# Second layer norm and image transposes moved into the experts of layer 0, group by group, on one Trainium2 core

## Chip, cores, metric

One core of a Trainium2 chip runs the whole program. Its five engines run streams of their own and meet only at semaphores: TensorE (PE: matmuls and transposes into the eight PSUM banks), VectorE (DVE), ScalarE (ACT), GpSimd (POOL) and SyncE (SP, which issues transfers). The metric is device time in microseconds, as median of several executions; less is better.

## What is computed

Two blocks, each a mixer and a mixture of experts, work on one image of 128 channels and 48 × 48 pixels, which the experts see as 2304 tokens of 128 values. What matters here is the end of the experts of layer 0 and the start of the second mixer:

```python
# experts (both layers): every expert on every token, weighted by the gate
for e in range(8):
    h = gelu(tokens @ w1[e] + b1[e])
    out = out + combine[:, e:e+1] * (h @ w2[e] + b2[e])
...
x = x + conv_mixer(layer_norm_over_channels(x))
# conv mixer: four depthwise 3x3 convolutions of its input, with batch norm and
u, v = relu(bn(dwconv0(h))), relu(bn(dwconv1(h)))
Dx, Dy = sigmoid(bn(dwconv2(h))), sigmoid(bn(dwconv3(h)))
# then ten steps that use u, v, Dx, Dy and the input f
h = h + 0.2 * (Dx*h_xx + Dy*h_yy + u*h_x + v*h_y + f)
```

## The kernel before

All orders are written out by hand: each engine's block lists its instructions, and `wait_ge` on counting semaphores ties them together. An engine that waits holds up all that is behind it in its list. There is no scheduler.

**Layout.** `X` and `XN` hold tokens on partitions, in 18 tiles of 128 tokens; `fpad` and `fstack` hold the image with channels on partitions and a border. Going from one to the other takes TensorE transposes into PSUM and copies out of it. There are six groups of three tiles (`G`, an eighth-row band of 8 image rows each) for norms, transposes and the convolution, and five groups (`MG`) of three or four tiles, 462 or 460 tokens, for the experts.

**Experts (`moe_pe`, `moe_act`, `moe_dve`, `moe_pool`).** A *unit* u is one expert on one group: u = 8g + e, 40 units a layer. On TensorE a unit is: `spread(u+3)` (the gate weights of a later unit, one bf16 matmul), `up(u+10)` (three f32r matmuls), `down(u)` (three f32r matmuls on split operands, or one plain f32 matmul where `whole(u)` holds: the first 3 and last 7 units; the first of a group has the b2 matmul ahead). ScalarE does GELU of unit u+10 and `high(u+2)`, the rounded part of the split; VectorE multiplies by the gate (`gate(u)`); the low part of the split (`low`) is VectorE's at every fourth unit and POOL's otherwise (L309). When a group's eighth `down` is done, ScalarE evacuates the sum (`evac`, at u % 8 = 1 of the next group), TensorE transposes it back to tokens (`back`, u % 8 = 2), VectorE adds it to `X` (`add_out`, u % 8 = 4) and takes its statistics (`stat`, u % 8 = 6).

**Between the experts and the time steps.** After the last group: statistics of all 18 tiles, square root on ScalarE (its table loaded for it), scale and shift of 18 tiles shared by VectorE (12) and ScalarE (6), TensorE transposes group by group (`group_to_ch(2, g)`, with `keep_warm`, matmuls that keep the engine active and whose result is unused), and ScalarE copies each group out three times: the two 64-partition halves of `fstack` in rounded form, and `fpad`. VectorE makes the low parts of the halves (`low_f`). TensorE then runs the convolution from `fstack`, 288 matmuls: `uv(g)` (36 for a group, all nine taps of u and v) and `dxy(g)` for groups 2 to 5 (16 or 20: the first four or five taps of Dx and Dy). VectorE does the remaining taps of Dx and Dy in three chunks of two groups (`convolve`, 18, 10 and 8 operations), starting chunks 1 and 2 from what TensorE did, which ScalarE copies over (`xtaps_out(g)`; `dxy(4)` and `dxy(5)` reuse the banks of `dxy(2)` and `dxy(3)`, and wait for that copy, `xtap_ready`). ScalarE also brings u and v out (`uv_out`), makes `fdhi` (rounded input), the first state `hA`, and the rounded weights of layer 1, `whi`. Then VectorE joins the coefficients and the steps start.

Of the kernel before, what the change touches and what calls it, by code (L numbers as in the profile page):

```python
# [17 lines left out]
P = 128  # L18
T = N // P
GT = 3  # L20
# [3 lines left out]
E = 8  # L24
# [27 lines left out]
SPLIT = 2  # L52


def program(nc, x_d, wq_d, wv_d, bqv_d, dft_d, syn_d, ident_d, identb_d, sel_d, rout_d, w_d, b1_d, b2_d, pick_d,
# [5 lines left out]
    with ctx:  # L61
# [50 lines left out]
        warm = sb("warm", [P, 16])  # L112

# [77 lines left out]
        pd_mul, pd_sum, pd_h = sem("pd_mul"), sem("pd_sum"), sem("pd_h")  # L191
        o_ready, otr_done, x3_ready = sem("o_ready"), sem("otr_done"), sem("x3_ready")
# [38 lines left out]
        def whole(u):  # L231
            return u < 3 or u >= UNITS - 7

        def on_dve(u):
            return not whole(u) and u % 4 == 3

        def on_pool(u):
            return not whole(u) and u % 4 != 3

        def rank(kind, u):  # L240
            return sum(kind(k) for k in range(u + 1))

        def split(u):
            return not whole(u)
# [45 lines left out]
        def _(pool):  # L290
# [4 lines left out]

            def residual(l):
                pool.wait_ge(ln_dve, G * (2 * l + 2))
                pool.wait_ge(ln_act, G * (2 * l + 2))
                for t in (slice(0, T // 2), slice(T // 2, T)):
                    nc.gpsimd.dma_start(flat(X[:, t, :]), flat(XN[:, t, :]), accum_op=ADD).then_inc(moe[l]["res_done"], 16)  # L300

            def moe_pool(l):
                m = moe[l]
                residual(l)
                for u in range(UNITS):
                    if on_pool(u):
                        w = width(u // E)
                        pool.wait_ge(m["hi_ready"], rank(split, u))
                        nc.gpsimd.tensor_tensor(hlo[:, u % 4, 0:w], hs[:, u % 4, 0:w],  # L309
                                                hhi[:, u % 4, 0:w].bitcast(f32), SUB).then_inc(m["lo_pool"], 1)  # L310

            nc.gpsimd.memset(warm[:, 0:1], 1.0).then_inc(warm_set, 1)
            nc.gpsimd.memset(ones[:, :], 1.0)
            for e in range(E):
# [74 lines left out]
        def _(act):  # L389
            loads = []  # L390

            def std(li):
                act.wait_ge(ln_var, li + 1)
# [11 lines left out]
            def evac_ct(li, g):  # L405
                act.wait_ge(tr_done, G * li + g + 1)
                b, src = g % 2, B[g % 2][:, 0:GN]
                if li == 2:
                    rows = slice(1 + GR * g, 1 + GR * (g + 1))
                    for h in range(2):  # L410
                        nc.scalar.copy(fstack[h][half(h), rows, 1:1 + W], bimg(b)[half(h)])
                    nc.scalar.copy(fpad[:, rows, 1:1 + W], bimg(b)).then_inc(ct_ready, 1)
                elif li == 0:
# [6 lines left out]
            def to_ch(li):  # L420
                act.wait_ge(ln_fac, li + 1)
# [6 lines left out]
            def split_weights(l):  # L428
# [3 lines left out]
                nc.scalar.copy(whi[:, :, :, :], wraw[:, :, :, :]).then_inc(whi_ready, 1)  # L432

            def moe_act(l):
# [34 lines left out]
                for u in range(UNITS):  # L469
# [3 lines left out]
                    if u + SPLIT < UNITS and split(u + SPLIT):  # L473
# [53 lines left out]

            def uv_out(g):
                for h in range(2):
                    k = 2 * g + h  # L530
                    act.wait_ge(cpe_done, k + 1)
                    for j, buf in enumerate((a_xp, a_ym)):
                        last = nc.scalar.activation(buf[half(h), gcol(g)], B[4 + k % 4][half(j), 0:GN], ACT.Relu,
                                                    bias=bbi[half(j), h:h + 1], scale=bsc[half(j), h:h + 1])
                    last.then_inc(uv_ready, 1)
# [20 lines left out]
            uv_out(0)  # L556
# [3 lines left out]
            uv_out(1)  # L560
# [44 lines left out]
        def _(dve):  # L605
# [22 lines left out]
            def norm(li, eps):  # L628
# [8 lines left out]
                dve.wait_ge(ln_std, li + 1)  # L637
# [80 lines left out]

            def moe_dve(l):
# [12 lines left out]
                def low(u):  # L732
                    w = width(u // E)
                    dve.wait_ge(m["hi_ready"], rank(split, u))
# [10 lines left out]
                def stat(g):  # L745
                    dve.wait_ge(m["x_out"], g + 1)
                    for t in range(mtiles(g).start, mtiles(g).stop):
                        last = nc.vector.bn_stats(stats[:, t, :], X[:, t, :])
                    return last
# [3 lines left out]
                for u in range(UNITS):  # L753
                    gate(u)
                    if u >= 1 and on_dve(u - 1):
                        low(u - 1)
                    if u > E and u % E == 4:
                        add_out(u // E - 1)
                    if u > E and u % E == 6 and l == 0:
                        stat(u // E - 1)  # L760
                add_out(MG - 1)
                if l == 0:
                    link(stat(MG - 1))
# [81 lines left out]
            norm(2, 1e-6)  # L845

            def low_f(g):
                rows = slice(1 + GR * g, 1 + GR * (g + 1))
                dve.wait_ge(ct_ready, 2 * G + g + 1)
                for h in range(2):  # L850
                    last = tt(fstack[h][half(1 - h), rows, 1:1 + W], fpad[half(h), rows, 1:1 + W],
                              fstack[h][half(h), rows, 1:1 + W].bitcast(f32), SUB)
                last.then_inc(flo_ready, 1)

            def convolve(c, first, end):
                def tap(j, k):
                    return win(fpad, CR * c, CR, k // 3 - 1, k % 3 - 1), cw[:, TAPS * j + k:TAPS * j + k + 1]

# [475 lines left out]
```

## Time and profile before

| | us |
|---|---|
| median of three runs (434.91 to 435.05) | 434.96 |
| the profiled execution | 437.64 |
| its span | 435.8 |
| PE busy in the span | 416.6 (96%) |
| DVE busy | 342.7 (79%) |
| ACT busy | 217.1 (50%) |
| POOL busy | 134.8 (31%) |

Busy times of engines overlap, and the share over the whole span mixes stages with different limits. The chain that ended last is 80% TensorE, 9% VectorE, 6% ScalarE. The experts of layer 0 run from 66 to 135 us, the second norm and its transposes to 149, the convolution to 199, the ten steps to 349, and the experts of layer 1 after that.

### The profile page before, as it was taken

The page shows a single profiled execution, that of the slowest core. Times are in us where ns is not written, and L with a number is a line of the kernel's source. Part 1 is how long each engine was busy: PE and PEld are TensorE (multiplying, and loading weights), DVE is VectorE, ACT ScalarE, POOL GpSimd, SP SyncE. Part 2 cuts the span into 40 slices and gives each one's busy share as a digit, 9 for nine tenths or more (in the row PEclk, how much of TensorE's full clock was granted, in tenths as well). Part 3 has the DMA queues.
Part 4 walks back from the last instruction along what each step waited for, and adds up shares of the span by engine and source line. Part 5 has one row for each costly group of instructions (what it writes and reads, how often), then busy time and mean ns, then how long its engine had stood idle before and what let it go on. Part 6 is the DMA issues. An engine that isn't in the chain of part 4 may idle for free.

```text
span 435.8 us, 5930 instructions
## 1 busy us (share of the span) xinstructions
PE 416.6 (96%) x2104; PEld 315.8 (72%) x2104; DVE 342.7 (79%) x594; ACT 217.1 (50%) x524; POOL 134.8 (31%) x146
## 2 busy tenths in 40 slices
PE   5999999999999999998999999999999998999996
PEld 5876997677766899997756666666666696677763
DVE  5885957565566899997999999999999788554553
ACT  2646076677743999572123322232223368577660
POOL 5609610255540000002133233322332501155550
PEclk9999977999999999999999999999999999999999
DMA  8400023000002000003667788777977505000001
GB/s 260 129 2 1 2 51 60 0 2 0 0 2 97 2 0 2 0 2 59 110 125 134 137 162 144 132 129 136 179 129 129 106 0 111 0 2 18 26 18 48
DMA packets 14415, 28.79 MB, mean 66 GB/s; under 512 B 1892, under 2 KB 6959, under 8 KB 14071
## 3 DMA queue, kind: packets, MB, share of 16 engines
q0 software_dynamic: 7776, 22.02, 27.8%
q1 hardware_dynamic: 6092, 6.24, 4.7%
q8 instruction: 15, 0.25, 0.2%
q10 hardware_dynamic: 522, 0.21, 0.2%
q14 instruction: 10, 0.08, 0.1%
HBM read 5.26 MB, written 1.18 MB: 15 GB/s over the span
## 4 chain that ended last, share of the span: by engine, by line
PE 80%; DVE 9%; ACT 6%; issue 2%; DMA 1%; POOL 1%; ACTq 0%; DVEq 0%
PE B L1194 24%; PE B L1151 10%; PE B L970 8%; PE B L973 6%; PE B L975 5%; PE B L974 5%; PE B L1041 4%; PE B L1019 3%; DVE prod L918 3%; PE B L1202 2%; PE B L1201 2%; PE B L1087 2%; PE B L1001 2%; PE B L985 2%; ACT hg L449 1%
## 5 line engine op out<-in xcount | busy, mean ns | idle before, releaser
L1194 PE MATMUL B<-prod,ident 128*128 128x384 f32 x240 | 84.7, 491 | 2.0 <-DVE prod L918 1.8
L367 POOL DMA_DIRECT2D prod<-prod x40 | 33.9, 848 | 149.4 <-DVE prod L918 141.5
L309 POOL TENSOR_TENSOR hlo<-hs,hhi 128x460 fp32r<-128x460 f32 (+1 forms) x44 | 52.3, 1190 | 73.5 <-ACT hhi L455 73.5
L730 DVE TENSOR_TENSOR hs<-hg,B 128x460 f32<-128x460 f32 (+1 forms) x80 | 49.1, 631 | 26.6 <-PE B L1019 26.4
L449 ACT ACTIVATE hg<-B,b 128x460 f32<-128x460 f32 (+1 forms) x80 | 51.4, 645 | 35.1 <-PE B L975 29.0
L1194 PEld LDWEIGHTS B<-prod,ident 128*128 128x128 f32 x240 | 43.9, 189 | 32.5 <-DVE prod L918 8.2
L970 PE MATMUL B<-ident 128*128 128x128 f32 x384 | 51.2, 287 | 4.6 <-DMA ident<-ident_in 4.6
L1151 PE MATMUL B<-fstack,taps 128*128 128x384 f32 x288 | 52.9, 344 | 0.0
L1151 PEld LDWEIGHTS B<-fstack,taps 128*128 128x128 f32 x288 | 52.0, 188 | 0.0
L970 PEld LDWEIGHTS B<-ident 128*128 128x128 f32 x384 | 47.8, 200 | 4.9 <-DMA ident<-ident_in 4.6
L918 DVE TENSOR_TENSOR prod<-hA,stepc 128x2304 f32<-128x2304 f32 (+1 forms) x20 | 42.5, 2155 | 4.8 <-issue 3.8
L918 DVE TENSOR_TENSOR prod<-hB,stepc 128x2304 f32<-128x2304 f32 (+1 forms) x20 | 42.5, 2155 | 0.9
L973 PE MATMUL B<-chi,whi 128*128 128x460 f32 (+1 forms) x80 | 41.7, 521 | 0.4 <-ACT hg L449 0.2
L455 ACT CAST hhi<-hs 128x460 fp32r<-128x460 f32 (+1 forms) x60 | 34.0, 570 | 0.0
L975 PE MATMUL B<-chi,wlo 128*128 128x460 f32 (+1 forms) x80 | 30.4, 380 | 0.0
L974 PE MATMUL B<-clo,whi 128*128 128x460 f32 (+1 forms) x80 | 30.2, 378 | 0.0
L1019 PE MATMUL B<-combT,sel 72*128 72x460 bf16 (+1 forms) x80 | 28.8, 368 | 0.8 <-DVE hs L730 0.8
L1194 PE MATMUL B<-XN,ident 128*128 128x384 f32 x80 | 29.1, 486 | 0.0
L578 ACT COPY hB<-B 128x8 f32<-128x8 f32 x30 | 5.2, 174 | 47.9 <-PE B L1194 47.6
L1201 PE MATMUL B<-fdhi,identr 128*128 128x384 f32 x60 | 25.6, 427 | 0.0
L973 PE MATMUL B<-hhi,whi 128*128 128x460 f32 (+1 forms) x60 | 24.4, 407 | 0.5 <-POOL hlo L309 0.5
L578 ACT COPY hA<-B 128x8 f32<-128x8 f32 x24 | 4.1, 173 | 41.0 <-PE B L1194 40.8
(189 smaller groups left out, 774.6 us busy)
## 6 DMA issues: line engine op xcount, KB each, us to landing
prod<-prod POOLq DMA_DIRECT2D x40, 384.0 KB, 4.2
XN<-XN POOLq DMA_DIRECT2D x10, 384.0 KB, 4.5
X<-XN POOLq DMA_DIRECT2D x4, 576.0 KB, 6.5
wraw<-w_in SPq DMA_DIRECT2D x2, 1024.0 KB, 8.5
X<-x_in SPq DMA_DIRECT2D x6, 192.0 KB, 4.2
dft<-dft_in SPq DMA_DIRECT2D x1, 850.5 KB
out<-X SPq DMA_DIRECT2D x3, 256.0 KB, 2.3
syn<-syn_in SPq DMA_DIRECT2D x1, 567.0 KB
```

Of the source, the lines that this page charges most:

```text
L309: nc.gpsimd.tensor_tensor(hlo[:, u % 4, 0:w], hs[:, u % 4, 0:w], hhi[:, u % 4, 0:w].bitcast(f32), SUB).then_inc(m["lo_pool"], 1)
L449: nc.scalar.activation(hg[:, u % AHEAD, 0:w], B[4 + u % 2][:, 0:w], ACT.Gelu, bias=b1[:, l, u % E:u % E + 1]).then_inc(m["gelu_done"], 1)
L730: tt(hs[:, u % 4, 0:w], hg[:, u % AHEAD, 0:w], sbank(u)[:, 0:w], MUL).then_inc(m["hs_ready"], 1)
L918: return tt(out, state, co, MUL)
L970: mmul(B[b][:, 0:P], ident[:, :], ident[:, :], start=True, stop=True)
L973: mmul(out, ahi, bhi, start=start, stop=False)
L974: mmul(out, ahi, blo, start=False, stop=False)
L975: return mmul(out, alo, bhi, start=False, stop=stop)
L1019: mmul(sbank(u)[:, 0:width(u // E)], sel[:, u % E, :], combT[:, mcol(u // E)], start=True, stop=True).then_inc(m["spread_done"], 1)
L1151: last = mmul(bimg(bank), taps[:, h, k, first + q, :], src, start=(q == 0 and k == 0), stop=(q == n - 1 and k == 1))
L1194: ins = mmul(B[g][:, 0:GN], ident[:, :], pslot(c, k)[:, h:h + GN], start=False, stop=last)
L1201: mmul(B[g][:, 0:GN], identr[:, :], fdhi[:, gcol(g)], start=True, stop=False)
```

## The change

- The statistics of a group are turned into mean and variance as soon as they are there (`spread_of`, VectorE), and the reciprocal standard deviation is a power of −0.5 on POOL (`rstd`), so ScalarE needs no square-root table here. VectorE then normalises the group's tiles (`normal`, now all 18 tiles), TensorE transposes three of them into bank 0 (`to_state`), VectorE copies `fpad` (`state_copy`), ScalarE the two halves (`state_halves`), VectorE makes the low parts (`low_f`). For groups 0 to 2 each of these has a unit inside the loop of layer 0; the rest follows the loop.
- `back(g)` waits for `state_halves(g−1)` and `state_copy(g−1)` too, since they read the bank that it writes.
- `evac` moves from u % 8 = 1 to 0, `back` from 2 to 1, `add_out` from 4 to 5, in both layers.
- In layer 0, units 15, 23 and 31 become `whole` (one f32 matmul, no split).
- After the loop: three taps of `uv(0)`, the last `back`, the rest of `uv(0)`, the last two `to_state`, then `uv(1)`, then `dxy`. The warm-up matmuls between the experts and the convolution are gone; those at the very start are 24 instead of 32.
- On ScalarE `uv_out(0)` moves ahead of `fdhi`, and `uv_out(1)` ahead of `xtaps_out(2)`.
- VectorE's first four tap operations stand ahead of the last group's addition.

```diff
-        def whole(u):
-            return u < 3 or u >= UNITS - 7
+        def whole(l, u):
+            return u < 3 or u >= UNITS - 7 or (l == 0 and u > E and u % E == 7)
...
+            def rstd(g):
+                t = mtiles(g)
+                pool.wait_ge(ln2_var, g + 1)
+                nc.gpsimd.tensor_tensor(lnt[:, 7, t], lnt[:, 4, t], minus_half[:, 0:t.stop - t.start],
+                                        ALU.pow).then_inc(ln2_rstd, 1)
...
+                    if l == 0 and u > E and u % E == 7:
+                        rstd(u // E - 1)
...
-                    if u % E == 1 and u > E:
+                    if u % E == 0 and u:
                         evac(u // E - 1)
+                    if l == 0 and u >= 2 * E and u % E == 0:
+                        state_halves(u // E - 2)
+                if l == 0:
+                    state_halves(MG - 2)
                 evac(MG - 1)
+                if l == 0:
+                    state_halves(4)
+                    state_halves(5)
...
-            load_table(ACT.Sqrt)
-            std(2)
-            act.wait_ge(pads_done, 1)
-            to_ch(2)
...
             load_table(ACT.Sigmoid)
-            act.wait_ge(ct_ready, 3 * G)
+            uv_out(0)
+            act.wait_ge(fpd_ready, G)
...
-            uv_out(0)
+            uv_out(1)
             xtaps_out(2)
             xtaps_out(3)
             dxy_out(0)
-            uv_out(1)
...
+                    if l == 0 and u >= 2 * E:
+                        if u % E == 0:
+                            normal(u // E - 2)
+                        if u % E == 2:
+                            state_copy(u // E - 2)
+                        if u % E == 4:
+                            low_f(u // E - 2)
+                if l == 0:
+                    normal(MG - 2)
+                    state_copy(MG - 2)
+                    low_f(MG - 2)
+                    convolve(0, 0, 2)
                 add_out(MG - 1)
...
+            def back(l, g):
+                m = moe[l]
+                pe.wait_ge(m["acc_ready"], g + 1)
+                if g:
+                    pe.wait_ge(m["x_out"], g)
+                if l == 0 and g:
+                    pe.wait_ge(fst_ready, g)
+                    pe.wait_ge(fpd_ready, g)
...
+            def to_state(j):
+                pe.wait_ge(ln2_x, min(j + 1, MG))
+                for k in range(GT):
+                    last = tr(btile(j // 5, k), XN[:, GT * j + k, :], ident[:, :])
+                last.then_inc(ftr_done, 1)
...
                     down(u)
+                    if l == 0 and u > E and u % E == 6:
+                        to_state(u // E - 1)
...
-            keep_warm(32)
+            keep_warm(24)
...
-            pe.wait_ge(ct_ready, 3 * G)
+            to_state(4)
+            to_state(5)
+            uv(1)
+            pe.wait_ge(fst_ready, G)
+            pe.wait_ge(fpd_ready, G)
             dxy(2)
             dxy(3)
-            uv(1)
             dxy(4)
```

TensorE in the convolution, before: the last half of `uv(0)` is over, and the rows are those of `dxy(2)`'s second half and `dxy(3)` (eights), `uv(1)` (18 and 18) and the first half of `dxy(4)`.

```order
L1151 MATMUL B<-fstack,taps 128x384 [waits flo_ready]
L1151 MATMUL B<-fstack,taps 128x384 x7
L1151 MATMUL B<-fstack,taps 128x384 [waits flo_ready]
L1151 MATMUL B<-fstack,taps 128x384 x7
L1151 MATMUL B<-fstack,taps 128x384 [waits flo_ready]
L1151 MATMUL B<-fstack,taps 128x384 x17
L1151 MATMUL B<-fstack,taps 128x384 [waits flo_ready]
L1151 MATMUL B<-fstack,taps 128x384 x17
L1151 MATMUL B<-fstack,taps 128x384 [waits flo_ready,xtap_ready]
L1151 MATMUL B<-fstack,taps 128x384 x9
```

The same place after the change: the second half of `uv(1)`, then `dxy(2)` and `dxy(3)` (four eights), then the first half of `dxy(4)`.

```order
L1218 MATMUL B<-fstack,taps 128x384 [waits flo_ready]
L1218 MATMUL B<-fstack,taps 128x384 x17
L1218 MATMUL B<-fstack,taps 128x384 [waits flo_ready,fpd_ready,fst_ready]
L1218 MATMUL B<-fstack,taps 128x384 x7
L1218 MATMUL B<-fstack,taps 128x384 [waits flo_ready]
L1218 MATMUL B<-fstack,taps 128x384 x7
L1218 MATMUL B<-fstack,taps 128x384 [waits flo_ready]
L1218 MATMUL B<-fstack,taps 128x384 x7
L1218 MATMUL B<-fstack,taps 128x384 [waits flo_ready]
L1218 MATMUL B<-fstack,taps 128x384 x7
L1218 MATMUL B<-fstack,taps 128x384 [waits flo_ready,xtap_ready]
L1218 MATMUL B<-fstack,taps 128x384 x9
```

`uv(1)` no longer lies between `dxy(3)` and `dxy(4)`; the matmul that waits for `xtap_ready` follows `dxy(3)` at once.

ScalarE between its last halves and the first `xtaps_out`, before (`stepc` and `XN` from `B` under L541 are `xtaps_out`, L533 is `uv_out`):

```order
L398 ACT_TABLE_LOAD
L398 ACTIVATE warm<-warm 128x1
L517 ACTIVATE fdhi<-fpad 128x384 [waits ct_ready]
L517 ACTIVATE fdhi<-fpad 128x384 x5
L524 COPY hA<-fpad 128x48x48
L524 COPY hA<-fpad 128x48 x4
L432 CAST whi<-wraw 128x2048 [waits x_out0,ld_w]
L533 ACTIVATE stepc<-B,bnt 64x384 [waits cpe_done]
L533 ACTIVATE stepc<-B,bnt 64x384
L533 ACTIVATE stepc<-B,bnt 64x384 [waits cpe_done]
L533 ACTIVATE stepc<-B,bnt 64x384
L541 COPY stepc<-B 64x384 [waits xtap_done]
```

After the change, the end of that stretch (`uv_out` is L541 here and `xtaps_out` L564; `uv_out(0)`, four rows like the L541 ones below, stands directly behind the table load):

```order
L549 ACTIVATE fdhi<-fpad 128x384 [waits fpd_ready]
L549 ACTIVATE fdhi<-fpad 128x384 x5
L556 COPY hA<-fpad 128x48x48
L556 COPY hA<-fpad 128x48 x4
L442 CAST whi<-wraw 128x2048 [waits x_out0,ld_w]
L541 ACTIVATE stepc<-B,bnt 64x384 [waits cpe_done]
L541 ACTIVATE stepc<-B,bnt 64x384
L541 ACTIVATE stepc<-B,bnt 64x384 [waits cpe_done]
L541 ACTIVATE stepc<-B,bnt 64x384
L564 COPY stepc<-B 64x384 [waits xtap_done]
```

Two `uv_out` instead of one stand ahead of the first `xtaps_out`, one on each side of `fdhi`, `hA` and `whi`.

## Rows read from the trace of the kernel before

**Rows 1.** Timeline of TensorE in the experts: start us, us, engine, line, operation.

```profile
91.55 0.37 PE L1019 MATMUL B<-combT,sel 72*128 72x462 bf16 x1
...
93.01 0.37 PE L1019 MATMUL B<-combT,sel 72*128 72x462 bf16 x1
...
93.63 0.37 PE L975 MATMUL B<-chi,wlo 128*128 128x460 f32 x1
94.25 0.55 PE L1058 MATMUL B<-ident,CT 128*128 128x128 f32 x3 [0.24 <-ACT CT L459]
```

**Rows 2.** Chain of waits that ended last: start us, us, what.

```profile
19.50 4.91 PE B L970 x44
...
66.07 0.58 PE B L973
66.66 0.39 PE B L974
...
78.72 0.78 PE B L1041 x2
...
135.33 0.55 ACT CT L459
...
192.45 2.81 DVE fdlo L904 x6
```

**Rows 3.** Timeline of TensorE in the convolution.

```profile
148.69 50.26 PE L1151 MATMUL B<-fstack,taps 128*128 128x384 f32 x276
```

**Rows 4.** Timeline of TensorE at the start.

```profile
4.60 9.21 PE L970 MATMUL B<-ident 128*128 128x128 f32 x64 [4.60 <-DMA ident<-ident_in]
```

**Rows 5.** Timeline of VectorE at the start.

```profile
10.35 3.16 DVE L642 TENSOR_SCALAR XN<-X,lnt 128x128 f32<-128x128 f32 x12
```

**Rows 6.** Timeline of ScalarE in the experts and in the second norm's transposes.

```profile
92.64 0.64 ACT L449 ACTIVATE hg<-B,b 128x460 f32<-128x460 f32 x1 [0.55 <-PE B L975]
...
93.64 0.55 ACT L459 COPY CT<-B 128x462 f32<-128x462 f32 x1
...
141.19 0.96 ACT L411 CAST fstack<-B 64x384 fp32r<-64x384 f32 x2 [0.32 <-PE B L985]
```

**Rows 7.** Groups of POOL's instructions by line: busy us, mean ns, idle before.

```profile
L309 POOL TENSOR_TENSOR hlo<-hs,hhi 128x460 fp32r<-128x460 f32 x26 | 30.9, 1188 | 24.1 <-ACT hhi L455 24.1
...
L349 POOL TENSOR_TENSOR cstlo<-par,csthi 128x56 fp32r<-128x56 f32 x1 | 0.3, 303 | 0.0
```

**Rows 8.** Timeline of VectorE, second norm to second chunk of taps.

```profile
138.25 0.19 DVE L630 TENSOR_TENSOR lnt<-stats 128x18 f32<-128x18 f32 x1
...
138.97 0.18 DVE L635 SCALAR_TENSOR_TENSOR lnt<-lnt 128x18 f32<-128x18 f32 x1
...
143.01 1.12 DVE L851 TENSOR_TENSOR fstack<-fpad,fstack 64x384 fp32r<-64x384 f32 x2
...
147.30 0.62 DVE L867 TENSOR_SCALAR XN<-fpad,par 128x768 f32<-128x768 f32 x1
...
153.94 1.02 DVE L867 SCALAR_TENSOR_TENSOR XN<-fpad,par,XN 128x768 f32<-128x768 f32 x1
...
166.96 1.00 DVE L867 SCALAR_TENSOR_TENSOR XN<-fpad,par,XN 128x768 f32<-128x768 f32 x1
```

**Rows 9.** Timeline of ScalarE from its last halves to the first `xtaps_out`.

```profile
150.95 1.28 ACT L398 ACT_TABLE_LOAD   x1
...
152.36 2.58 ACT L517 ACTIVATE fdhi<-fpad 128x384 fp32r<-128x384 f32 x6
...
159.29 2.72 ACT L533 ACTIVATE stepc<-B,bnt 64x384 f32<-64x384 f32 x4
162.03 0.47 ACT L541 COPY stepc<-B 64x384 f32<-64x384 f32 x1
```

**Rows 10.** Busy us by engine (with counts), granted TensorE clock, DMA, GB/s, by stretch.

```profile
59.50:60.00 0.50, 0.50 (x4) 0.50 (x4) 0.05 (x1) 0.50 (x3) 0.00 (x0) 0.59 0.00 0
...
69.50:70.00 0.50, 0.50 (x3) 0.48 (x3) 0.50 (x6) 0.23 (x1) 0.00 (x0) 0.67 0.00 0
```

More of the change, by code:

```diff
@@ L229, in btile, with on_dve, on_pool, rank @@
             return B[b][:, P * k:P * (k + 1)]
-        def whole(u):
-            return u < 3 or u >= UNITS - 7
[L234 to L244, printed above, removed]
+        def whole(l, u):
+            return u < 3 or u >= UNITS - 7 or (l == 0 and u > E and u % E == 7)
+        def on_dve(l, u):
+            return not whole(l, u) and u % 4 == 3
+        def on_pool(l, u):
+            return not whole(l, u) and u % 4 != 3
+        def rank(kind, l, u):
+            return sum(kind(l, k) for k in range(u + 1))
+        def split(l, u):
+            return not whole(l, u)
         def mcol(g):
@@ L405, in evac_ct @@
             def evac_ct(li, g):
[L406 to L413, printed above, removed]
+                act.wait_ge(tr_done, G * NTH[li] + g + 1)
+                src = B[g % 2][:, 0:GN]
+                if li == 0:
                     nc.scalar.activation(absx[:, gcol(g)], src, ACT.Abs)
@@ L432, in split_weights, with state_halves @@
                 nc.scalar.copy(whi[:, :, :, :], wraw[:, :, :, :]).then_inc(whi_ready, 1)
+            def state_halves(j):
+                act.wait_ge(fpd_ready, j + 1)
+                if j == 0:
+                    act.wait_ge(pads_done, 1)
+                rows = slice(1 + GR * j, 1 + GR * (j + 1))
+                for h in range(2):
+                    last = nc.scalar.copy(fstack[h][half(h), rows, 1:1 + W], bimg(j // 5)[half(h)])
+                last.then_inc(fst_ready, 1)
             def moe_act(l):
@@ L526, in _ @@
             split_weights(1)
[L528 to L535, printed above, removed]
             def xtaps_out(g):
@@ L717, in route, with spread_of, normal, state_copy @@
                     part_to(2, 7)(t).then_inc(comb_ready, 1)
+            def spread_of(g):
+                t = mtiles(g)
+                me, qe, mo, qo = (stats[:, t, k] for k in (1, 2, 4, 5))
+                dve.wait_ge(dve_step, chain[0])
+                tt(lnt[:, 0, t], me, mo, ADD)
+                tt(lnt[:, 1, t], me, mo, SUB)
+                link(tt(lnt[:, 2, t], qe, qo, ADD))
+                ts(lnt[:, 2, t], lnt[:, 2, t], 1.0 / C, 1e-6, MUL, ADD)
+                link(tt(lnt[:, 3, t], lnt[:, 1, t], lnt[:, 1, t], MUL))
+                stt(lnt[:, 4, t], lnt[:, 3, t], 0.25, lnt[:, 2, t], MUL, ADD).then_inc(ln2_var, 1)
+                mark(ts(lnt[:, 6, t], lnt[:, 0, t], 0.5, None, MUL))
+            def normal(g):
+                dve.wait_ge(dve_step, chain[0])
+                dve.wait_ge(ln2_rstd, g + 1)
+                for t in range(mtiles(g).start, mtiles(g).stop):
+                    last = ts(XN[:, t, :], X[:, t, :], lnt[:, 6, t:t + 1], lnt[:, 7, t:t + 1], SUB, MUL)
+                last.then_inc(ln2_x, 1)
+            def state_copy(j):
+                rows = slice(1 + GR * j, 1 + GR * (j + 1))
+                dve.wait_ge(ftr_done, j + 1)
+                nc.vector.tensor_copy(fpad[:, rows, 1:1 + W], bimg(j // 5)).then_inc(fpd_ready, 1)
+            def low_f(g):
+                rows = slice(1 + GR * g, 1 + GR * (g + 1))
+                dve.wait_ge(fst_ready, g + 1)
+                dve.wait_ge(fpd_ready, g + 1)
+                for h in range(2):
+                    last = tt(fstack[h][half(1 - h), rows, 1:1 + W], fpad[half(h), rows, 1:1 + W],
+                              fstack[h][half(h), rows, 1:1 + W].bitcast(f32), SUB)
+                last.then_inc(flo_ready, 1)
             def moe_dve(l):
@@ L844, in _ @@
             moe_dve(0)
[L845 to L859, printed above, removed]
-                dx, dy = img(a_c[:, ccol(c)]), img(dyt[:, ccol(c)])
-                if first and first == XT[c]:
-                    dve.wait_ge(xtap_ready, 2 * c)
-                for k in range(first, end):
-                    for j, acc in ((3, dy), (2, dx)):
-                        src, wgt = tap(j, k)
-                        ins = stt(acc, src, wgt, acc, MUL, ADD) if k else ts(acc, src, wgt, None, MUL)
-                        if k < TAPS - 1:
-                            step(ins)
-                        else:
-                            ins.then_inc(cdve_done, 1)
-                            if j == 3:
-                                dve.wait_ge(dve_step, chain[0])
             def coefficients(g, n):
@@ L1050, in down @@
                         last.then_inc(m["acc_done"], 1)
-                def back(g):
-                    pe.wait_ge(m["acc_ready"], g + 1)
-                    if g:
-                        pe.wait_ge(m["x_out"], g)
-                    t = mtiles(g)
-                    for k in range(t.start, t.stop):
-                        last = tr(btile(0, k - t.start), CT[:, P * k:P * (k + 1)], ident[:, :])
-                    last.then_inc(m["acct_done"], 1)
                 pe.wait_ge(wsplit, l + 1)
```

113 lines of the change are left out of this document (73 added, 40 removed).

## The prediction

> **What bounds the kernel now.** I read the chain of waits first, then the timelines of the four engines from 75 to 200 us, then the granted clock by stretches. All times below are on the clock of the profiled execution of before, which took 437.64 us around a span of 435.8; the median of the runs shown is 434.96, 0.6% less, so the sum is made as differences and put on the median. Under 0.2% (0.87 us) a change of this kernel can't be told from none.
>
> TensorE holds the chain nearly throughout. Inside the experts of layer 0 it needs 1.46 us for a unit: the spread that opens a unit is at 91.55 and the next at 93.01 [rows 1]. The last unit ends at 135.3, where ScalarE evacuates the last group [rows 2]. Then come the second norm and its transposes, and the convolution: 276 of its 288 matmuls run from 148.69 without a hole, 50.26 us, 0.182 us each, until 198.95 [rows 3]. VectorE's own share of the convolution ends at 192.45 + 2.81 = 195.3 [rows 2], so TensorE decides when the time steps start, with VectorE 3.6 us behind. The change can earn what lies between 135.3 and 148.69, and only if the work that it puts into the experts finds holes there, and VectorE and ScalarE then keep up.
>
> **Edit 1, fewer warm-up matmuls.** 8 of 32 go. The 64 rows of the 32 end near 13.8 [rows 4]; a matmul is two rows, and once the engine is at speed 44 rows take 4.91 us, 0.112 each [rows 2]. So 16 × 0.112 = 1.8 us less. What waits behind them, the first transposes, needs tiles which VectorE makes from 10.35, 0.263 us each [rows 5], so the first group is there at 10.9, before the 11.9 at which it is now wanted, and the last (12 × 0.263) at 13.5, long before its turn. Nothing else comes later: **−1.8**.
>
> **Edit 2, evacuation, transposes back and addition moved by a unit, in both layers.** Today `back` waits on TensorE from 93.63 + 0.21 = 93.84 to 94.25 [rows 1] for ScalarE, whose GELU starts at 92.64, the rounding follows and the evacuation ends at 94.19 [rows 6]. One unit earlier the same three run while TensorE also has the b2 matmul (0.21) to do, so 0.2 of the 0.41 remain. Three groups in layer 1: **−0.6**. (In layer 0 only the first group keeps this gain, −0.2.)
>
> **Edit 3, norm and transposes inside the experts.** I lay the rows out unit by unit from unit 8. The moved transposes cost TensorE what they cost today, only earlier; what is new is where it waits. Counted from the start of a unit, GELU begins at 1.10, rounding at 1.64, evacuation at 2.1 (92.64 lies 1.09 behind 91.55 [rows 1, 6]).
>
> - `to_state(j)` stands behind unit 8j+14. VectorE normalises that group after POOL's `pow`, which is queued behind the subtraction of unit 8j+14. That one gets its input 2.2 us into unit 8j+12 and takes 1.19 [rows 7], so `pow` starts at 3.5 and ends at 3.5 + P; three tiles take 0.8, four 1.05 [rows 5]; the transposes may start at 4.45 + P or 4.75 + P. TensorE is there after three units, at 4.4. It waits 0.1 + P or 0.35 + P, three times in the loop.
> - P, the price of a `pow` over 3 or 4 columns on POOL, stands in no row. Below: the 128×56 subtraction, 0.30, whose work is larger and simpler; no reason excludes 0.1 for an even shorter one. Above: the 128×460 one, 1.19 [rows 7]. I take **P = 0.3**, the row nearest in size, and keep 0.1 and 1.19 for the range. It enters five times.
> - The transposes themselves: 0.39 for three (94.25 to the next matmul is 0.30, plus a handover).
> - `back(g)`, g from 1, now also waits for `state_halves(g−1)`, which ScalarE does behind the evacuation of the same unit: two copies, 0.96 [rows 6]. They end 3.65 into unit 8g+8 (1.10 + 0.54 + 0.47 + 0.45 + 0.96 and a handover); TensorE, 1.67 for that unit with its b2 matmul and 0.83 into the next, wants them at 2.5. It waits 1.15 where it waited 0.4: +0.75 twice, and 0.55 for the last group, where no GELU is ahead.
> - Units 15, 23 and 31 run one plain f32 matmul, 0.78 [rows 2], instead of three of 0.21: +0.15 each on TensorE; they free ScalarE and VectorE, where nothing ends last.
>
> VectorE holds some 10 us of work in the 12 us of a group, so its delays (it waits for `pow` with the gates queued behind) don't reach TensorE in the loop. The balance on TensorE against before: after the first `to_state` and its back +1.1 + P, after the second +2.7 + 2P, after the third +4.1 + 3P. At the end the fourth one is late. From the third `back` TensorE needs 131.9 + 3P to 138.4 + 3P for units 33 to 38, one plain f32 matmul each; VectorE, with the low parts of group 2, the addition and the statistics between its gates, has the last gate at 137.5 + 3P, then the seven small operations on the statistics, 0.9 (138.25 to 139.15 in before) [rows 8], `pow`, four tiles: 139.65 + 4P. The last unit ends at **140.8 + 4P**, 5.5 + 4P later than now.
>
> **Edit 4, the convolution without the stage before it.** TensorE goes on at once with 36 matmuls and the last `back`. VectorE meanwhile copies the fourth group of the image until 140.75, waits for ScalarE's halves until 141.9, makes the low parts (1.12) and the first four taps (0.55, 0.55, 0.93, 0.93; 14 taps lie between 153.94 and 166.96 [rows 8]), and adds the last group only then, at 146.0 (all + 4P). Statistics 0.9, small operations 0.9, P, tiles 1.05 and the addition itself 0.6 follow: the last two `to_state` start at **R = 149.6 + 5P**, TensorE having waited 1.3 + P there. In before the point with the same 252 matmuls ahead is 148.69 + 24 × 0.182 = 153.05. So far TensorE is 2.8 − 5P ahead (R + 0.65 for the six transposes).
>
> Then it loses this. The rows of the order show that `uv(1)` (36 matmuls) was put ahead of `dxy(2)` and `dxy(3)` (32), and `dxy(4)`, which needs a bank emptied by `xtaps_out(2)`, follows at once. TensorE is at `dxy(4)` at R + 0.65 + 68 × 0.182 = R + 13.0. ScalarE gets there so: two copies by VectorE and the last `state_halves` end at R + 3.2; then, from [rows 9], table load and its dummy 1.43, `uv_out(0)` 2.74, the stretch `fdhi`, `hA`, `whi` 159.29 − 152.36 = 6.93, `uv_out(1)` (ahead of `xtaps_out` now) another 2.74, four copies 1.96. That is 15.8, so R + 19.0. **TensorE stands still for 6.0 us.** In before `uv(1)` lay between `dxy(3)` and `dxy(4)` and one `uv_out` less was ahead: copies done at 162.03 + 1.96 = 164.0 [rows 9], TensorE there at 153.05 + 68 × 0.182 = 165.4, no wait. VectorE, which needs `xtaps_out(3)` at R + 21.0 for its second chunk and then as long as from 166.96 to 195.3 in before [rows 8], ends at R + 49.4, and TensorE at R + 0.65 + 6.0 + 45.9 = R + 52.5, so TensorE starts the steps, R − 146.4 later than today: **+3.2 + 5P, +4.7** with P = 0.3. (SP's load of layer 1's weights still follows the last unit, and `whi` asks for it some 18 us later, where it was 22.)
>
> **Edit 5, the clock.** During 6.0 us TensorE issues nothing. In this trace its granted clock fell to 0.50 (1.2 of 2.4 GHz) at 59.8, when it had done only small transposes and single warm-up matmuls, and was back at 69.8, though dense matmuls had begun at 66.07 [rows 2, 10]. A matmul of an up took 0.39 there [rows 2], instead of 0.21; 3.75 us at that pace lose 3.75 × (1 − 0.21/0.39) = 1.7. Bounds: 0, if the clock holds, and 1.7. A stretch of no work is weaker than the one at which it fell, so I take **+1.7**. The Trainium skill ("TensorE: Matmul & The Clock Gate", Part 1) says that the half clock is the default, that activity lifts it and idleness brings it back; by it the sum is the 1.7, by the clock holding it is 0; the trace's fall at 59.8 agrees.
>
> Sum: −1.8 − 0.6 + 4.7 + 1.7 = **+4.0: 439.0 us**.
>
> **Rivals.**
> 1. As above, but the clock holds in the 6.0 us: 437.3. For it: the one fall in the rows came behind sparse work, not behind a clean gap between dense matmuls.
> 2. The inserted steps fit. If ScalarE's copies and `pow` are ready whenever TensorE comes, the three waits in the loop, the back's and the end's vanish (about 3.7 + 4P), R is near 146, and even with the 6 us hole and the clock held it is 434.96 − 2.4 − 0.4 = 432.2, faster. It decides from R < 147.9. Against: the two copies stand behind the evacuation in the same unit, and that is 0.96 on a path which is late by 0.41 today.
> 3. `pow` is dear. At 1.19 it adds 5 × 0.89 = 4.5: 441.8 with the clock held, 443.5 without.
> 4. Gains and losses cancel (R near 148.8 with the clock held): within 0.9 of 434.96.
>
> **How the numbers follow.** Forecast 0.47, rival 1 0.22, rival 2 0.15, rival 3 0.09, rival 4 0.07. Faster by over 0.2%: 0.15, rival 2. Within: 0.08, rival 4 with a little of rival 1. Slower: 0.77. The range leaves out the far halves of rivals 2 and 3: 432.5 to 442.5; with the forecast's own P between 0.1 and 0.6 it is 438.0 to 440.5.
>
> **What the profile after would show.** A hole of about 6 us on TensorE in the convolution in front of a `dxy(4)` matmul, released by ScalarE's copies, with the granted clock at 0.50 behind it; holes of about 1 us before the second and third `back`, released by the `fstack` copies; short ones before each `to_state`, released by VectorE's tiles, which wait for POOL. The start of the steps 2 to 5 us later than 199 counted from the first transposes, and the start of layer 1 likewise. I am wrong if `dxy(4)` doesn't wait, if the last unit ends by 137 on the old clock, or if `pow` takes a microsecond.

## The result and the profile after

The changed kernel takes **451.82 us** (median of 4 executions, 446.68 to 454.81) against 434.94 of the kernel before, a ratio of **1.035 [1.031, 1.039]**: 16.9 us slower, where 4.0 were forecast and the range ended at 442.5. Executions of one kernel differ here by where and whether the granted TensorE clock falls, so a mean clock stands beside a time where that matters (0.962 to 0.983 after, 0.999 or 1.000 in most executions of before), and a ratio leaves out executions more than 1.5% above the fastest of their kernel (here 454.81, so that the median of after is 451.20 wherever a run is compared with it below). The profiled execution after took 452.44 us around a span of 450.6, 14.8 more than that of before.

The page after, busy tenths and granted clock in 40 slices of 11.3 us:

```profile
PE   6999998997788884999899999999999999899996
PEclk9995899999998898899999999999999999999999
```

TensorE now has holes from the tenth slice to the sixteenth (101 to 180 us), and its clock falls in four places. By stretch (busy us by engine with counts, granted clock, DMA):

```profile
33.00:48.00 15.00, 14.87 (x53) 9.50 (x53) 5.95 (x11) 5.93 (x14) 10.48 (x9) 0.54 0.00 1
136.00:139.50 3.50, 3.05 (x8) 1.67 (x9) 2.03 (x5) 0.20 (x1) 0.05 (x1) 0.52 0.00 0
149.60:153.50 3.90, 3.90 (x15) 3.42 (x14) 2.82 (x6) 1.49 (x3) 0.00 (x0) 0.56 0.52 172
178.00:183.50 5.50, 4.45 (x14) 4.45 (x15) 2.52 (x3) 5.35 (x11) 0.00 (x0) 0.50 0.00 0
```

The longest waits of TensorE from 70 to 220 us (total, times, longest; a wait of several parts is listed under the last):

```profile
PE B L1088 <- DVE XN L757: 9.7, 5, 2.5
PE B L1218 <- ACT XN L564: 6.0, 1, 6.0
PE B L1082 <- ACT fstack L450: 2.4, 3, 1.1
```

L1088 is `to_state`, L1082 `back`, L1218 the convolution. The second row is the hole in front of `dxy(4)`, the third the wait of `back` for the halves. The first is the surprise. Timeline of TensorE at the marks that answer to [rows 1 to 3]:

```profile
92.05 0.37 PE L1097 MATMUL B<-combT,sel 72*128 72x462 bf16 x1
...
103.57 0.55 PE L1088 MATMUL B<-ident,XN 128*128 128x128 f32 x3 [1.99 <-DVE XN L757]
...
120.31 0.55 PE L1088 MATMUL B<-ident,XN 128*128 128x128 f32 x3 [2.46 <-DVE XN L757]
...
136.45 0.90 PE L1088 MATMUL B<-ident,XN 128*128 128x128 f32 x3 [2.12 <-DVE XN L757]
...
148.81 0.55 PE L1088 MATMUL B<-ident,XN 128*128 128x128 f32 x3 [1.99 <-DVE XN L757]
149.19 1.17 PE L1119 MATMUL B<-hs,wraw 128*128 128x460 f32 x2
...
159.83 0.88 PE L1088 MATMUL B<-ident,XN 128*128 128x128 f32 x6 [1.16 <-DVE XN L757]
160.47 12.55 PE L1218 MATMUL B<-fstack,taps 128*128 128x384 f32 x68
179.05 35.72 PE L1218 MATMUL B<-fstack,taps 128*128 128x384 f32 x184 [6.04 <-ACT XN L564]
```

The last unit ends at 150.36 and TensorE's convolution at 214.77. Stage by stage, on the profiled executions:

| stage | predicted | measured |
|---|---|---|
| to the spread at 91.55 [rows 1] | −1.8 | +0.5 (92.05) |
| from there to the end of the last unit, against 43.75 in before | +6.5 | +14.6 (58.31) |
| last unit to R (the last `to_state`) | 9.1 us | 9.5 us |
| R to the end of TensorE's convolution | 54.2 us | 54.9 us |
| start of the steps to the end, against before | −0.6 | −1.0 |

The stretch behind the loop came as worked out. The early stage and the loop did not: they hold 2.3 and 8.1 of the 10.8 us by which the profile misses the sum.

The start of the program differs between executions of one kernel by its clock, so the *stretch* from the spread at 91.55 (92.05 after) to the first matmul of the steps (200.94; 216.75) is the fairer measure. It takes 109.4 us before and 124.7 after: 15.3 more, where the sum had 6.4.

How the loop lost it: VectorE with the variance and the tiles of the first group, where the lines L745 to L751 are `spread_of` and L757 is `normal`,

```profile
98.06 1.01 DVE L745 TENSOR_TENSOR lnt<-stats 128x3 f32<-128x3 f32 x1
98.99 0.15 DVE L746 TENSOR_TENSOR lnt<-stats 128x3 f32<-128x3 f32 x1
...
99.33 1.19 DVE L749 TENSOR_TENSOR lnt<-lnt 128x3 f32<-128x3 f32 x1
...
101.79 1.73 DVE L757 TENSOR_SCALAR XN<-X,lnt 128x128 f32<-128x128 f32 x3 [0.46 <-POOL lnt L303]
```

and POOL over the same time, subtractions (L321) and the power (L303):

```profile
97.85 1.20 POOL L321 TENSOR_TENSOR hlo<-hs,hhi 128x462 fp32r<-128x462 f32 x1 [0.29 <-ACT hhi L474]
99.31 1.19 POOL L321 TENSOR_TENSOR hlo<-hs,hhi 128x462 fp32r<-128x462 f32 x1 [0.26 <-ACT hhi L474]
100.79 0.89 POOL L303 TENSOR_TENSOR lnt<-lnt,minus_half 128x3 f32<-128x3 f32 x1 [0.29 <-DVE lnt L750]
102.23 1.20 POOL L321 TENSOR_TENSOR hlo<-hs,hhi 128x460 fp32r<-128x460 f32 x1 [0.55 <-ACT hhi L474]
```

Lay the two over each other. An operation on three columns with both inputs in SBUF takes 0.15 us when POOL is idle (the one at 98.99 falls into the gap between 99.05 and 99.31) and 1.01 or 1.19 when a subtraction runs, and it ends when the subtraction ends (99.07 and 99.05; 100.52 and 100.50). The three tiles, 0.79 by [rows 5], take 1.73: they begin 0.44 ahead of the subtraction at 102.23 and end at 103.52, 0.09 behind it. TensorE starts `to_state` at 103.57. A held-up operation shows no idle time: it looks busy.

### The profile page after: what moved, and what is told of

It is laid out like the page before. It is cut to its first block, busy times and chain, and to the rows that moved or that the text cites. A ratio compares the mean times of both kernels' runs of the same rounds, so it can differ in the third digit from the quotient of the medians.

```text
span 450.6 us, 5803 instructions
## 1 busy us (share of the span) xinstructions
PE 415.5 (92%) x2025; PEld 311.1 (69%) x2025; DVE 354.6 (79%) x629; ACT 209.5 (46%) x506; POOL 139.5 (31%) x152
## 4 chain that ended last, share of the span: by engine, by line
PE 69%; DVE 16%; ACT 8%; issue 4%; POOL 1%; DMA 1%; ACTq 0%; DVEq 0%
PE B L1262 23%; PE B L1218 6%; PE B L1029 6%; PE B L1032 4%; PE B L1034 4%; PE B L1033 4%; PE B L1119 3%; PE B L1097 3%; PE B L1159 3%; DVE prod L977 3%; PE B L1270 2%; PE B L1269 2%; DVE XN L757 2%; ACT stepc L541 1%; DVE hs L785 1%
## 5 line engine op out<-in xcount | busy, mean ns | idle before, releaser
L321 POOL TENSOR_TENSOR hlo<-hs,hhi 128x460 fp32r<-128x460 f32 (+1 forms) x44 | 52.3, 1189 | 73.5 <-ACT hhi L474 73.5
L785 DVE TENSOR_TENSOR hs<-hg,B 128x460 f32<-128x460 f32 (+1 forms) x80 | 49.8, 631 | 27.5 <-PE B L1097 26.9
L1218 PE MATMUL B<-fstack,taps 128*128 128x384 f32 x288 | 56.8, 359 | 6.0 <-ACT XN L564 6.0
L1218 PEld LDWEIGHTS B<-fstack,taps 128*128 128x128 f32 x288 | 55.1, 199 | 6.9 <-ACT XN L564 6.4
L1029 PE MATMUL B<-ident 128*128 128x128 f32 x308 | 41.6, 290 | 4.5 <-DMA ident<-ident_in 4.5
L1029 PEld LDWEIGHTS B<-ident 128*128 128x128 f32 x308 | 38.9, 203 | 4.8 <-DMA ident<-ident_in 4.5
L1032 PE MATMUL B<-chi,whi 128*128 128x460 f32 (+1 forms) x80 | 40.7, 509 | 0.8 <-ACT hg L468 0.4
L474 ACT CAST hhi<-hs 128x460 fp32r<-128x460 f32 (+1 forms) x57 | 32.4, 569 | 1.1 <-DVE hs L785 1.1
L1032 PE MATMUL B<-hhi,whi 128*128 128x460 f32 (+1 forms) x57 | 23.2, 408 | 0.4 <-POOL hlo L321 0.4
```

Source lines behind the costliest of these rows:

```text
L785: tt(hs[:, u % 4, 0:w], hg[:, u % AHEAD, 0:w], sbank(u)[:, 0:w], MUL).then_inc(m["hs_ready"], 1)
L1029: mmul(B[b][:, 0:P], ident[:, :], ident[:, :], start=True, stop=True)
L1032: mmul(out, ahi, bhi, start=start, stop=False)
L1218: last = mmul(bimg(bank), taps[:, h, k, first + q, :], src, start=(q == 0 and k == 0), stop=(q == n - 1 and k == 1))
```

## The experiments

Beside each time stands the stretch defined above, from the profiled execution.

**The subtractions of POOL out of the way.**

```diff
-            return ... or (l == 0 and u > E and u % E == 7)
+            return ... or (l == 0 and E + 4 < u and (u + 3) % E < 4)
```

> The changed kernel with units 8g+5 to 8g+8 of groups 1 to 3 run whole (plain f32), where it was 8g+7 alone, so POOL has no subtraction to do while VectorE makes the variance of a group and normalises it. Theory 1: in the loop VectorE's small operations and its normalisation stand still while a POOL subtraction runs (1.19 us for one of 128x3), and that is most of TensorE's waits of 1.99, 2.46 and 2.12 us for the normalised tiles. Then the small operations take 0.16 us each, the three tiles 0.8 instead of 1.73, those waits fall under 0.6 each, and the run takes 444 to 447 us, although TensorE pays 9 x 0.15 us for the plain matmuls. Theory 2: the waits come from the order (the steps stand behind gates that TensorE itself releases), not from slow operations. Then the waits stay near 2 us and the run takes 452 to 453.5.

439.2 us in four executions (438.3 to 439.9, clock 0.987 to 0.991), 445.5 in the profiled one, where the clock also fell from 33 to 48 us; ratio to before 1.010 [1.008, 1.013]. That is 12.0 less than the changed kernel, more than theory 1 asked, but part of it is the clock of the start: the stretch takes 117.4 us, 7.3 less. VectorE at the same place:

```profile
98.45 0.16 DVE L745 TENSOR_TENSOR lnt<-stats 128x3 f32<-128x3 f32 x1
...
98.87 0.15 DVE L749 TENSOR_TENSOR lnt<-lnt 128x3 f32<-128x3 f32 x1
...
100.29 0.85 DVE L757 TENSOR_SCALAR XN<-X,lnt 128x128 f32<-128x128 f32 x3 [0.30 <-POOL lnt L303]
```

The operations are short again, and TensorE starts the first three `to_state` without a wait; only the fourth and the last wait:

```profile
PE B L1088 <- DVE XN L757: 4.1, 2, 2.1
```

Theory 2 falls. The 7.3 are the three waits (6.6) and a hole in the convolution of 4.5 instead of 6.0, with other changes that go both ways (the plain matmuls cost TensorE time). The edit also takes work from ScalarE and VectorE, so the time alone doesn't single out POOL; the rows do, by the lengths of the operations.

**The power made cheap.** `ALU.pow` becomes a multiplication.

> The changed kernel with the power on POOL replaced by a multiplication of a constant tile of the same shape; the reciprocal standard deviation is left out of the result (a constant stands in its place). Theory 1: the power itself is what takes 0.87 and 1.01 us, the multiplication takes 0.1 to 0.3, and the normalisation is then done before POOL's next subtraction starts: the waits for the normalised tiles fall by 0.6 to 1.5 us each, the run takes 446 to 449 us. Theory 2: any POOL operation on so small a tile costs 0.9 us there, or the wait is set elsewhere: no change, 451 to 452.5.

438.96 us (438.7 to 439.7, clock 0.990 to 0.992): 12.2 less, beyond theory 1. In the profile 5.7 of the gain lie ahead of the stretch, where the edit changes nothing and the clock of after fell; the stretch takes 116.5 us, 8.2 less. POOL and VectorE at the first group:

```profile
95.09 0.20 POOL L303 TENSOR_TENSOR lnt<-minus_half 128x3 f32<-128x3 f32 x1 [0.30 <-DVE lnt L750]
96.53 1.18 POOL L321 TENSOR_TENSOR hlo<-hs,hhi 128x460 fp32r<-128x460 f32 x1 [1.24 <-ACT hhi L474]
```

```profile
95.54 0.85 DVE L757 TENSOR_SCALAR XN<-X,lnt 128x128 f32<-128x128 f32 x3
```

The multiplication takes 0.20 against 0.89, and so the tiles are done at 96.39, before POOL's next subtraction at 96.53: the late power costs twice, by itself and by what the tiles then run into. `to_state` waits 0.57, 0.69 and 0.70 in the loop, near the 0.4, 0.65 and 0.4 of the prediction with its P = 0.3. So the place of the steps was worked out rightly, and the price of the power and its collision were not. The first experiment keeps the dear power, this one the held-up `spread_of`; to take either away is enough for most of the three waits in the loop.

**The warm-up matmuls back.** `keep_warm(24)` becomes 32.

> The changed kernel with 32 warm-up matmuls at the start again, as before the change, instead of 24. Theory 1: with 24 of them the granted clock falls to a half between 33.5 and 47 us, and with 32 it falls between 59.8 and 69.8 instead, as in the kernel before; the spread of unit 6 is then at 85.5 us instead of 86.0 and the run takes about 451.3. Theory 2: where the clock falls has nothing to do with the eight matmuls; then the run is longer by the 1.2 us by which the first transposes start later, 453.

452.19 us (450.9 to 456.8), no clear difference from 451.20. In its profile the clock is 1.00 from 33 to 48 us, but not later (same columns as above):

```profile
33.00:48.00 15.00, 14.41 (x88) 9.89 (x88) 10.32 (x24) 7.43 (x18) 13.85 (x11) 1.00 0.00 1
114.00:122.00 8.00, 6.42 (x17) 4.42 (x17) 3.80 (x7) 1.93 (x4) 2.10 (x2) 0.57 0.00 0
135.00:141.00 6.00, 6.00 (x19) 3.48 (x19) 4.30 (x8) 1.40 (x3) 0.00 (x0) 0.72 0.00 0
171.00:179.00 8.00, 2.45 (x8) 2.46 (x9) 4.44 (x6) 7.78 (x14) 0.00 (x0) 0.63 0.00 0
```

The early fall is gone in this execution, the fall at 59.8 that theory 1 expected isn't there either, and there are falls further on. The spread that theory 1 put at 85.5, half a microsecond ahead of the changed kernel's, comes at 82.27. Neither theory is borne out by the time. The stretch takes 125.2 us, as in the changed kernel (124.7): the loss is there without the early fall.

**Work for the hole.** One line more on TensorE:

```diff
             dxy(3)
+            uv(2)
             dxy(4)
             dxy(5)
-            for g in range(2, G):
+            for g in range(3, G):
```

> The changed kernel with the 36 matmuls of uv(2) between dxy(3) and dxy(4), so that TensorE has 6.5 us of work while ScalarE gets to the copies that dxy(4) waits for. Theory 1: the hole of 6.0 us in front of dxy(4) and the half clock behind it (178 to 183 us) are gone, TensorE ends its convolution 7 to 8 us earlier, and what then decides when the steps start is VectorE, which ends at 210.4 us now as before, 4.4 us ahead of TensorE: the run takes about 447.5. Theory 2: VectorE's third chunk or ScalarE's copies come later by what uv(2) puts ahead of dxy(4) and dxy(5), and the steps start as late as they do: 450.5 to 452.

441.4, 442.1 and 446.0 us, and a fourth execution of 450.4 with a lower clock (0.966): 9.1 less by the median of the three, with falls of the clock in other places than in the changed kernel, so the stretch says more: 117.2 us, 7.5 less. The convolution runs through, and VectorE decides:

```profile
86.82 0.37 PE L1097 MATMUL B<-combT,sel 72*128 72x462 bf16 x1
...
155.04 45.94 PE L1218 MATMUL B<-fstack,taps 128*128 128x384 f32 x252
...
204.04 0.41 PE L1270 MATMUL B<-fdhi,identr 128*128 128x384 f32 x1 [0.84 <-issue]
```

252 matmuls in 45.94 us against 6.04 idle and 48.27 for them in the changed kernel (12.55 + 35.72). From R (154.40) to the first matmul of the steps it is 49.6 us, against 56.9 from 159.83 to 216.75 in the changed kernel. That is 7.3 us: theory 1 holds, and VectorE's bound is looser than the 4.4 us that it put down.

**Two small parts alone, on the kernel before.** The shift of `evac`, `back` and `add_out`:

> The kernel before with the evacuation one unit earlier (u % 8 = 0), the transposes back one unit earlier (1) and the addition one unit later (5), in both layers, and nothing else of the change. Theory 1: of each wait of 0.41 us in the loop about 0.2 go, three times in each layer: 433.7 to 434.4 us. Theory 2: TensorE waits for ScalarE's evacuation as long as before, since GELU, rounding and evacuation stand in the same order: 434.9, no change.

434.03 us, ratio 0.998 [0.995, 1.001]; where the clock held (0.997 or more) 433.45, against 434.67 of before. In the loop of layer 0 the waits for the evacuation go from 1.4 us in four to

```profile
PE B L1058 <- ACT CT L459: 0.6, 1, 0.6
```

and from the same 1.4 to 0.6 in layer 1. The 0.8 us lie in theory 1's range; the time by itself can't be told from none. And the 24 warm-up matmuls:

> The kernel before with 24 warm-up matmuls at the start instead of 32, and nothing else of the change. Theory 1: sixteen rows less, and the granted clock holds as it does in the runs of the kernel before: 433.1 to 433.8 us. Theory 2: with fewer of them the clock falls early in some or all executions, as in the profile of the changed kernel (33.5 to 47 us): 436 to 441, with a wide spread.

Both theories show: nine of twelve executions have clock 0.997 or more and take 432.0 to 434.6 (median 432.85, against 434.67 for the 19 of 23 executions of before with such a clock: −1.8, as predicted); the other three take 438.2, 442.4 and 442.5 with 0.984 and 0.971. Ratio 0.9965 [0.9932, 0.9999].

**Both cures together.** The whole units and `uv(2)`:

> The changed kernel with both edits of two earlier experiments, the whole units 8g+5 to 8g+8 and uv(2) ahead of dxy(4). Theory 1: the two causes lie apart in time, so the gains add up: 451.8 - 12.5 - 7.7 = 431.6 if VectorE lets them, 434 to 436 if its end (some 3 to 4 us ahead of TensorE's in the changed kernel) binds. Theory 2: both gains were the same few microseconds of half clock: 437 to 439.

434.1 and 435.6 us with clock 0.990, 444.7 and 445.6 with 0.965 and 0.960. The first two lie where theory 1 put the run with VectorE as bound. An interval can't be given from two, but the stretch shows it more plainly: 109.8 us, where 124.7 − 7.3 − 7.5 = 109.9 if the two gains add up, and where before takes 109.4. The two causes together are thus nearly the whole of the 15.3; with both gone the change gains nothing and loses nothing there.

**The end rebuilt.** Behind the loop, on TensorE:

```diff
             convolve(4, 0, 0, 0, TAPS, range(3))
             back(0, MG - 1)
+            to_state(3)
             convolve(4, 0, 0, 0, TAPS, range(3, TAPS)).then_inc(cpe_done, 1)
```

and on VectorE:

```diff
                     normal(MG - 2)
-                    state_copy(MG - 2)
-                    low_f(MG - 2)
-                    convolve(0, 0, 2)
                 add_out(MG - 1)
...
                     spread_of(MG - 1)
+                    state_copy(3)
                     normal(MG - 1)
+                    low_f(3)
                     state_copy(4)
                     state_copy(5)
+                    convolve(0, 0, 2)
```

> The changed kernel with those two edits and a rebuilt end: in layer 0 the transposes back at u % 8 = 2 again; behind the loop the last group's transposes back and its addition, statistics and normalisation go ahead of the fourth group's transposes (which go to bank 1) and copies; ScalarE loads its table behind the last evacuation and does whi, uv_out(1) and the first copies for VectorE ahead of fdhi and hA. Theory 1: no wait over 0.5 us is left on TensorE between unit 8 and the end of the convolution, the steps start 5 to 8 us earlier than in the kernel before, and the run takes 427 to 431. Theory 2: the group-by-group norm costs more than it hides also when TensorE has no hole (more plain matmuls, VectorE's tiles and copies): VectorE ends the convolution last and the run takes 434 to 438.

Three executions with clock 0.992 to 0.996 took 429.4 to 432.7, three with 0.953 to 0.965 took 441.6 to 445.9; ratio 0.989 [0.982, 0.995] for the first three. The stretch takes 107.9 us. The end has no hole any more, but the loop has two, 2.10 and 1.98 us, that the first experiment did not have: theory 1 is wrong on the loop. With `back` a unit later, the addition, statistics, power and tiles of the group may well be later too; the next run bears on it.

So `back` went to its place in the change, the halves ahead of the evacuation, and the copy of the image one unit earlier:

```diff
+                    if l == 0 and u >= 2 * E and u % E == 0:
+                        state_halves(u // E - 2)
                     if u % E == 0 and u:
                         evac(u // E - 1)
-                    if l == 0 and u >= 2 * E and u % E == 0:
-                        state_halves(u // E - 2)
...
-                        if u % E == 2:
+                        if u % E == 1:
                             state_copy(u // E - 2)
```

> The rebuilt kernel (whole units 8g+5 to 8g+8, uv(2) ahead of dxy(4), rebuilt end) with the transposes back at u % 8 = 1 again, as in the change, and with ScalarE's halves ahead of the evacuation and VectorE's image copy one unit earlier (u % 8 = 1). Theory 1: the later transposes back were what made TensorE wait 2.1 and 2.0 us for the normalised tiles in the rebuilt kernel, since the group's whole chain hangs on them; and the halves behind the evacuation were what made the back wait 0.95 us. With both undone TensorE has no wait over 0.5 us in the loop and ends its last down at 135 to 136 us instead of 139.7: 427 to 430 where the clock holds. Theory 2: the chain of one group is longer than its 11.7 us in any order, the waits only move: 430 to 433. Where the clock falls at 33 to 47 us, some 9 us more in both.

**427.73 us** (426.9 to 430.2, five executions, clock 0.990 to 0.999): ratio to before **0.985 [0.982, 0.987]**. This beats both kernels; the stretch takes 103.4 us. Waits of TensorE from 70 to 220 us, all of them:

```profile
PE B L1266 <- DVE prod L977: 3.1, 1, 3.1
PE B L1082 <- ACT CT L479: 1.8, 2, 0.9
PE B L1097 <- DVE hs L785: 0.4, 1, 0.4
```

No wait for the tiles is left. `back` still waits 0.9 twice, now for the evacuation behind the halves, so "no wait over 0.5" is not met; the last down ends at 133.8, earlier than the 135 to 136 expected. Theory 2 falls. The edits were made together, so what each is worth isn't shown.

> The same kernel with 32 warm-up matmuls at the start instead of 24. Theory 1: the early half clock (33 to 47 us), which costs some 9 us, is seen only with 24 of them; with 32 nearly all executions lie together, 2 us above the undisturbed ones with 24. Theory 2: the early half clock comes with 32 as often as with 24; then the executions spread as widely.

430.7 us, ratio 0.993 [0.990, 0.996]; five of eight executions at 428.7 to 430.8, three at 433.1 to 433.7 (clock 0.984). The five with 24 have clocks of 0.990 or more, so by these none had the early fall, and the theories can't be told apart; 32 cost 3.0 us, ahead of the stretch, which again takes 103.4.

## Why the prediction was wrong

The direction and the mechanism of the end were right, the size was not: +4.0 forecast, +16.9 measured.

- **Edit 1** was −1.8 and is −1.8 by itself where the clock holds. In the profile of after the clock was at half speed from 33 to 48 us instead. The spread with which the stretch begins comes at 92.05 there, and at 86.34 and 86.82 in two profiles with 24 warm-ups and no early fall (the cheap power, `uv(2)` first): 5.2 to 5.7 us. The sum took for granted that the one fall of before [rows 10] would stay; it lies in the profiled execution of before (437.64), and not in those that make its median. Of seven other profiles with 24 warm-up matmuls, one (that of the first experiment) has the early fall. Why it comes in some executions is open.
- **Edit 2** was −0.8 with the first group of layer 0, and the stages behind the start of the steps show −1.0 in the changed kernel.
- **Edit 3** holds the failed step. P was taken as 0.3, from "the row nearest in size", which is another operation; it is 0.87 for three columns and 1.01 for four (near the upper bound of 1.19): some +0.6 each time. (That `pow` takes a microsecond was one of the signs of being wrong that the prediction named.) The sentence that VectorE's delays "don't reach TensorE in the loop" and the 0.8 us for three tiles failed with it. Written out for the first group: the power 0.6 longer, its start 0.3 later since `spread_of` was held up while POOL subtracted, the tiles 0.9 longer, together 1.8 on a wait forecast at 0.4; 1.99 was measured. The four waits at the loop's `to_state` are 8.6 us (1.99, 2.46, 2.12, 1.99) instead of 3.0. The half clock from 136 to 139.5 that follows the third adds 3.5 × (1 − 0.52) = 1.7. That is 7.3 of the 8.1. The next point takes 0.8 off again, so 1.6 of the 8.1 is put down to no row.
- The waits of `back` for the halves were forecast as 1.15, 1.15 and about 0.95, and are 1.08, 1.08 and 0.27.
- **Edit 4** came as written: the hole is 6.04 us for 6.0, between R and the end of the convolution 54.9 for 54.2, and VectorE ahead of TensorE.
- **Edit 5** counted one fall; it cost 35.72 − 184 × 0.182 = 2.2 for 1.7. The falls at the shorter holes had no term, and the rival that let the clock hold was the wrong way to doubt it. The fall at 59.8, which the prediction calls in agreement with idleness bringing the half clock, came when TensorE had been busy for 11.37 of 11.5 us with small work; what agrees are the falls in the profile after, near 136.1 and 177.1, which came while it waited.
- **The rivals**: "pow is dear" named the right operation with 443.5 and a chance of 0.09, but as five additions; that a late power sends the tiles into POOL's next subtraction was in no case, and the range therefore ended 9 us short. The rival in which the steps fit (432.2) comes nearest to the rebuilt kernel with the halves first, at 427.7, though that one has no hole of 6 us either.

A rule that bore on this was left unweighed. In before VectorE's one operation in the loop with both inputs in SBUF, `low`, falls from 85 us on into POOL's pauses (as from 87.70 to 88.34, with POOL's subtractions ending at 87.47 and starting at 89.22; the longest overlap is 0.12 us), so no row shown there holds the collision. The Trainium skill ("SBUF — State Buffer", Who interferes with whom) says that VectorE and GpSimd share one pair of ports as an exclusive lock held for a whole instruction, which VectorE takes with two inputs in SBUF (against a GpSimd operation that reads SBUF) or with a fast `tensor_scalar`. By that rule each operation of `spread_of` and `normal` that meets a subtraction [rows 7] could cost up to its length more. The trace agrees: 1.19 us for 0.15, and the gates (L785), which read one input from PSUM, take 0.63 with a subtraction running or not.

What stays open is why the clock falls early in some executions, and so how much of the 16.9 it holds in the median. As an estimate from the rows: 434.67 of before where the clock holds, −1.8 for the warm-ups, +15.3 for the stretch, −1.0 behind it and +5.2 for the early fall make 452.4, and the profiled execution took 452.44. Without the early fall it would be 447.2; the execution of after with the highest clock (0.983) took 446.68. That this one had no early fall was not seen, as only one execution was profiled.

## What to carry to other kernels

A step moved into a loop is to be priced with what the other engines run at that moment: ask which POOL operation is under way when VectorE's operations with two inputs in SBUF, or tiles like those of `normal`, come, and allow for its whole length. An operation that no row shows wants a measurement of its own before its price is entered five times. A hole on TensorE can cost more than its length: with three of the five longest from 70 to 220 us in the changed kernel came half clock, worth 1.7 to 2.2 us each.

## What the runs showed of the hardware

- A power on POOL over three columns took 0.85 to 0.89 us, over four 1.01 to 1.02; a multiplication of the same shapes 0.19 to 0.20.
- VectorE's operation on 128 × 3 with two inputs in SBUF took 0.15 us alone and up to 1.19 while POOL subtracted, ending within 0.02 us of POOL. Three normalised tiles took 0.85 to 0.86 alone, and 1.73 or 1.75 with a subtraction among them.
- The granted clock fell to a half (1.2 of 2.4 GHz) in or just behind waits of TensorE as short as 2.0 and 2.1 us (149.6 and 136 us in the profile after), and did not at others of 2.0 and 2.5 (at 103.57 and 120.31 in the same execution).
- The same program ran with a mean clock of 0.971 and of 1.000 in different executions (442.4 and 432.8 us, 24 warm-up matmuls alone).
